# Row sums by small transfers, output bias on VectorE, and one group of nodes normalised inside the last wide layer

## The edit

The four matmuls with `sel` go, and so do VectorE's reads of their results. SyncE moves each half of a group's row sums from one partition to 128 partitions by transfers of 128 elements, eight per group and 32 per batch; VectorE adds the halves later. ScalarE waits for the transfers before it overwrites a buffer of `agg`, and VectorE before it writes the low part of the messages over them. GpSimd's bias and mask products go; VectorE adds the bias and then masks tile by tile. Group 1's sum, variance and normalisation move from inside wide layer 1 to after it.

```diff
-    OUT_AFTER, SUM_AFTER, VAR_AFTER, NORM_AFTER = (18, 20), (21, 25), (22, 26), (24, 28)
+    OUT_AFTER, SUM_AFTER, VAR_AFTER, NORM_AFTER = (18, 20), 21, 22, 25
...
+                for g in range(NG):
+                    sp.wait_ge(agg_ready, b * AGG_ALL + (AGG_L1 + g + 1))
+                    for half in range(2):
+                        at = (half + 1) * C - 1
+                        for c in range(G):
+                            t = g * G + c
+                            sp.dma_start(half_sums[:, half, t:t + 1], agg[at:at + 1, g % 2, c * P:(c + 1) * P],
+                                         allow_slow_non_contiguous=True).then_inc(sums_turned[g % 2], DMA)
...
-                    for c in range(G):
-                        at = (g % 2) * G + c
-                        last = pe.matmul(ps[:, g // 2 * 2, at:at + 1], agg[:, g % 2, c * P:(c + 1) * P], sel[:, :],
-                                         start=True, stop=True)
-                    last.then_inc(rowsum_done, 1)
...
-                act.wait_ge(rowsum_done, b * NG + 1)
+                act.wait_ge(sums_turned[0], DMA * 4 * G * b + DMA * 2 * G)
                 keep_agg(ACC_L1, 2, 2)
...
-                act.wait_ge(rowsum_done, b * NG + 2)
+                act.wait_ge(sums_turned[1], DMA * 4 * G * b + DMA * 2 * G)
                 keep_agg(ACC_L1, 3, 3)
...
                     dve.wait_ge(msg_hi_ready, b * 2 * NG + (layer * NG + g + 1))
+                    if layer == 0 and g >= 2:
+                        dve.wait_ge(sums_turned[g % 2], DMA * 4 * G * (b + 1))
...
-                    dve.wait_ge(rowsum_read, (b + 1) * 2)
+                    for half in range(2):
+                        dve.wait_ge(sums_turned[half], DMA * 4 * G * (b + 1))
+                    link(dve.scalar_tensor_tensor(rowsum[:, :], half_sums[:, 0, :], 1.0, half_sums[:, 1, :],
+                                                  ALU.add, ALU.add))
...
-                post_L1(b, 2, result, seen, grp)
-                post_L1(b, 3, result, seen, grp)
+                for g in range(1, NG):
+                    sum_L1(b, g, result, seen)
+                    layer_norm(b, X_L1, g, xa, yv_L1)
...
-                dve.tensor_mul(yv_L1[g % 2], r, over(grp(mask_b, g))).then_inc(post_read, 1)
+                dve.tensor_add(yv_L1[g % 2], r, boutb[:, :].unsqueeze(1).to_broadcast([P, G, C]))\
+                    .then_inc(post_read, 1)
                 seen(X_L1, g)
-                dve.wait_ge(x1m_ready, b * NG + (g + 1))
-                link(dve.tensor_add(yv_L1[g % 2], yv_L1[g % 2], x1m[:, g * G:(g + 1) * G, :]))
+                for c in range(G):
+                    t = g * G + c
+                    last = dve.scalar_tensor_tensor(yv_L1[g % 2][:, c, :], yv_L1[g % 2][:, c, :], mask[:, b, t:t + 1],
+                                                    xa[:, t, :], ALU.mult, ALU.add)
+                link(last)
...
-                for g in range(NG):
-                    pool.tensor_mul(grp(x1m, g), boutb[:, :].unsqueeze(1).to_broadcast([P, G, C]),
-                                    grp(mask_b, g).unsqueeze(2).to_broadcast([P, G, C])).then_inc(bout_masked, 1)
-                    pool.wait_ge(bout_masked, b * NG + (g + 1))
-                    pool.tensor_add(grp(x1m, g), grp(x1m, g), grp(xa, g)).then_inc(x1m_ready, 1)
```

More of the change, by code:

```diff
@@ L118, in adjacency_stack_kernel @@
         w0last = sb("w0last", [P, HID])
-        sel = sb("sel", [P, 1])
         xo = sb("xo", [P, T, C])
@@ L128, in adjacency_stack_kernel @@
         rowsum = sb("rowsum", [P, T])
+        half_sums = sb("half_sums", [P, 2, T])
         colsum = sb("colsum", [P, T])
@@ L151, in adjacency_stack_kernel @@
                  for i in range(2)]
-        x1m = xb
         x2b = work[:, 0, 0:T * C].rearrange("p (t c) -> p t c", c=C)
@@ L200, in adjacency_stack_kernel @@
         pair_rstd = sem("pair_rstd")
-        rowsum_done = sem("rowsum_done")
-        rowsum_read = sem("rowsum_read")
+        sums_turned = [sem(f"sums_turned{i}") for i in range(2)]
         msg_done = sem("msg_done")
@@ L217, in adjacency_stack_kernel @@
         dinv_set = sem("dinv_set")
-        bout_masked = sem("bout_masked")
-        x1m_ready = sem("x1m_ready")
         x2b_ready = sem("x2b_ready")
@@ L562, in batch @@
                 message(0, 2, w1)
-                pe.wait_ge(rowsum_read, b * 2 + 1)
                 for layer in range(2):
                     for n in range(TILES):
-                        if layer == 0 and n == T:
-                            pe.wait_ge(rowsum_read, b * 2 + 2)
                         if n < T and n % 4 == 0:
@@ L642, in _ @@
             pe.wait_ge(const_loaded, CONSTS * DMA)
-            pe.wait_ge(w0_ready, 2)
+            pe.wait_ge(w0_ready, 1)
             for b in range(B):
@@ L831, in _ @@
             dve.memset(xo[:, :, :], 1.0).then_inc(xo_set, 1)
-            dve.wait_ge(ident_step, 3)
-            dve.tensor_add(sel[:, :], ident[:, C - 1:C], ident[:, P - 1:P]).then_inc(w0_ready, 1)
             dve.wait_ge(const_loaded, CONSTS * DMA)
@@ L966, in batch @@
                     last.then_inc(x1_whole, 1)
[L968 to L972, removed]
+                dve.wait_ge(x1_whole, (b + 1) * NG)
                 def sum_columns(lo, hi):
@@ L1002, in batch @@
                 link(sum_columns(ACT_COLS, T))
-                keep_rowsum(0)
                 zero, safe, keep = tiny[:, 0, :], tiny[:, 1, :], tiny[:, 2, :]
@@ L1038, in batch @@
                             invert_columns()
-                        if layer == 0 and n == 11:
-                            keep_rowsum(1)
                         if layer == 0 and n == 13:
@@ L1044, in batch @@
                             keep_message(m, g, (b1b, b2b)[m])
[L1045 to L1050, removed]
-                post_L1(b, 2, result, seen, grp)
-                post_L1(b, 3, result, seen, grp)
+                        if layer == 1 and n == SUM_AFTER:
+                            sum_L1(b, 0, result, seen)
+                        if layer == 1 and n == VAR_AFTER:
+                            variance(yv_L1[0])
+                        if layer == 1 and n == NORM_AFTER:
+                            normalise(b, X_L1, 0, xa, yv_L1)
+                for g in range(1, NG):
+                    sum_L1(b, g, result, seen)
+                    layer_norm(b, X_L1, g, xa, yv_L1)
                 dve.wait_ge(dinv_ready, b + 1)
@@ L1070, in batch, with sum_L1 @@
                     layer_norm(b, X_L3, g, xb)
-            def sum_L1(b, g, result, seen, grp):
-                mask_b = mask[:, b, :] if isinstance(b, int) else \
-                    mask[:, bass.ds(b, 1), :].rearrange("p a t -> p (a t)")
+            def sum_L1(b, g, result, seen):
                 r = result(X_L1, g, 4 + g % 2)
-                dve.tensor_mul(yv_L1[g % 2], r, over(grp(mask_b, g))).then_inc(post_read, 1)
+                dve.tensor_add(yv_L1[g % 2], r, boutb[:, :].unsqueeze(1).to_broadcast([P, G, C]))\
+                    .then_inc(post_read, 1)
                 seen(X_L1, g)
-                dve.wait_ge(x1m_ready, b * NG + (g + 1))
-                link(dve.tensor_add(yv_L1[g % 2], yv_L1[g % 2], x1m[:, g * G:(g + 1) * G, :]))
-            def post_L1(b, g, result, seen, grp):
-                sum_L1(b, g, result, seen, grp)
-                layer_norm(b, X_L1, g, xa, yv_L1)
+                for c in range(G):
[3 more added lines that the diff above has]
+                link(last)
             def sum_L3(b, g, result, seen, grp):
```

## The program it belongs to

```python
# stage 2, per graph (adj is 2048x2048, x is 2048x64)
h = relu(adj @ (x @ W0 + b0))        # done as (adj @ [x, 1]) @ W0: a narrow product first
h = relu(adj @ (h @ W1 + b1))        # wide layer 0
h = relu(adj @ (h @ W2 + b2))        # wide layer 1
x = layernorm(x + (h @ Wout + bout) * mask)
...
# stage 4
row_sum = sum(adj + I, axis=-1)      # d = row_sum ** -0.5, on rows and columns
```

## Where the time went without the edit

| what | before |
|---|---|
| median time, 3 runs | 2463.45 us (2463.17 to 2465.03) |
| profiled execution | 2464.15 us, span 2461.9 us |
| TensorE matmul busy | 2302.7 us (94%) |
| VectorE busy | 1763.3 us (72%) |
| ScalarE busy | 1400.8 us (57%) |
| GpSimd busy | 846.1 us (34%) |
| second batch, narrow product of stage 2 | 424.5 to 462.4 us, TensorE 37.88 of 37.90 |
| second batch, both wide layers | 462.4 to 561.65 us, TensorE 97.81 of 99.25, VectorE 89.38 |
| second batch, next 38.35 us | TensorE 38.35, VectorE 16.83 |

### Profiler output for the unedited kernel

One profiled execution on the slowest core, in us unless ns is written; L12 is line 12 of the kernel. 1 busy time (PEld: TensorE's weight loads), 2 busy tenths in 40 slices (PEclk: granted clock), 3 DMA queues, 4 the chain that ended last, 5 costly groups with the idle time before them and its releaser, 6 DMA issues. The chain is left out here.

```text
span 2461.9 us, 31940 instructions
## 1 busy us (share of the span) xinstructions
PE 2302.7 (94%) x11576; PEld 1319.6 (54%) x11616; DVE 1763.3 (72%) x3726; ACT 1400.8 (57%) x1730; POOL 846.1 (34%) x665
## 2 busy tenths in 40 slices
PE   6899998999989998899998999889998899988998
PEld 5258452674526745267452774427744277542763
DVE  2989448894588935889369883688836988378884
ACT  6677166671666716666167662666526675266750
POOL 1802327023370234602346023550235503264042
PEclk9999999999999999999999999999999999999999
DMA  8500274002740027300372003720127101371000
GB/s 285 186 1 1 78 235 155 1 1 78 252 137 1 1 95 252 120 1 1 110 253 103 1 14 111 257 86 1 41 96 262 69 1 52 97 267 52 1 1 9
DMA packets 70334, 231.43 MB, mean 94 GB/s; under 512 B 40614, under 2 KB 41508, under 8 KB 48676
## 3 DMA queue, kind: packets, MB, share of 16 engines
q1 hardware_dynamic: 70180, 229.40, 27.4%
HBM read 225.18 MB, written 4.19 MB: 93 GB/s over the span
## 5 line engine op out<-in xcount | busy, mean ns | idle before, releaser
L993 DVE TENSOR_TENSOR adj_lo<-adjT,adj_hi 128x1024 fp32r<-128x1024 f32 x512 | 638.8, 1281 | 67.1 <-PE ps L430 42.3
L735 ACT ACTIVATE adj_hi<-adjT 128x1024 fp32r<-128x1024 f32 x512 | 540.9, 1060 | 200.0 <-PE ps L430 198.2
L428 PE MATMUL ps<-adj_hi,msg_hi 128*128 128x512 f32 x1024 | 412.5, 403 | 11.6 <-DVE adj_lo L993 9.4
L1107 POOL TENSOR_TENSOR rstd<-var,neghalf 128x4 f32<-128x4 f32 (+1 forms) x136 | 146.9, 1080 | 747.9 <-DVE var L853 660.3
L430 PE MATMUL ps<-adj_hi,msg_lo 128*128 128x512 f32 x1024 | 400.1, 391 | 0.0
L429 PE MATMUL ps<-adj_lo,msg_hi 128*128 128x512 f32 x1024 | 399.3, 390 | 0.0
L690 ACT ACTIVATE ps<-ps 128x1024 f32<-128x1024 f32 x256 | 259.3, 1016 | 145.3 <-PE ps L468 145.3
L1124 POOL TENSOR_TENSOR work<-rows,adjT 128x1024 f32<-128x1024 f32 x128 | 302.4, 2363 | 64.1 <-DMA rows<-in_adj 48.1
L895 DVE SCALAR_TENSOR_TENSOR work<-ps,work 128x1024 f32<-128x1024 f32 x256 | 304.0, 1223 | 15.5 <-ACT ps L690 2.2
L709 ACT ACTIVATE work<-ps 128x512 f32<-128x512 f32 x96 | 57.2, 595 | 431.3 <-PE ps L416 368.5
L1166 POOL TENSOR_TENSOR xb<-boutb,mask 128x256 f32<-128x256 f32 x32 | 50.5, 1578 | 724.3 <-DVE msg_lo L998 724.3
(11 more groups left out here) (99 smaller groups left out, 2578.2 us busy)
## 6 DMA issues: line engine op xcount, KB each, us to landing
rows<-in_adj SPq DMA_DIRECT2D x168, 1024.0 KB, 4.9
rows<-in_adj SPq DMA_DIRECT2D x56, 768.0 KB, 4.2
xa<-in_x SPq DMA_DIRECT2D x32, 128.0 KB, 2.5
out_x<-xb SPq DMA_DIRECT2D x32, 128.0 KB, 5.4
adjT<-in_L_gnn_U SPq DMA_DIRECT2D x1, 128.0 KB, 2.8
w<-in_L_gnn_W SPq DMA_DIRECT2D x2, 64.0 KB
b1b<-in_L_gnn_b SPq DMA_DIRECT2D x1, 64.0 KB
b2b<-in_L_gnn_b SPq DMA_DIRECT2D x1, 64.0 KB
```

Of the source, the lines that this page charges most:

```text
L428: pe.matmul(ps[:, g, :], msg_hi[:, k, :], adj_hi[:, h, o, :], start=(k == 0), stop=False)
L735: act.activation(adj_hi[:, n % HI_SLOTS, :, :], piece(n), ACT.Copy).then_inc(hi_ready, 1)
L993: dve.tensor_sub(adj_lo[:, n % LO_SLOTS, :, :], piece(n), adj_hi[:, n % HI_SLOTS, :, :].bitcast(fp32)).then_inc(lo_ready, 1)
```

## Measured

Faster: a run takes 2.2% less time than it did.

The changed kernel takes 2410.36 us (2407.77 to 2413.3), against 2464.14 us for the kernel before, measured beside it: a ratio of 0.978, 95% interval 0.9765 to 0.9799, or 53.8 us less. The forecast was 2438 us with 2424 as its lower end.

What follows compares the result with a forecast made beforehand. TensorE was to bound the wide layers, and the second stage's narrow product, with VectorE's column sums beside it, the part before; 2463 - 26 - 12 + 12 = 2437 us, predicted as 2438, 8 times in 10 between 2424 and 2456.

Steps and rivals of the forecast that it cites:

- Matmuls off TensorE's queue: Before and in the wide layers: four sets of removed matmuls, about 0.8 us each, in 8 batches save 26 us.
- Transfers of the row sums early enough: Before ScalarE overwrites the buffer: eight transfers take 4.6 us to issue, 2 to land, ending near 451 us, just in time.
- The strongest way to a slower kernel: 4-byte transfers at twice the price hold ScalarE's copies and TensorE some 5 us a batch: about 2477 us; slower, 0.09.
- Gain inside the wide layer: GpSimd's masking and group 1's normalisation leave the wide layer: TensorE gains 1.5 us a batch, 12 us in all.
- Tail: After the wide layer: three groups instead of two, the last ending near 576 us; TensorE waits 1.5 us a batch, 12 in all.
- Net: Whole kernel: 2463 - 26 - 12 + 12 = 2437 us.
- the two terms of 12 us: 12 us gained in the wide layer and 12 us lost in the tail, over all batches.

## Looking back

### Why the direction was right and the size wrong

The change takes 53.8 us off, and about half of it, 29.1 us, is the four matmuls per group with the selecting column: with the transfers in their place and nothing else changed the kernel took 2435.15 us against 2464.21. The other 24.8 us come out of the last wide layer. There TensorE works through pieces of six matmuls, 1.36 us each, and each needs one subtraction of VectorE; the forecast began with TensorE setting the pace, and in two stretches VectorE set it. Beside GpSimd's products of bias and mask a subtraction took 1.64 us instead of 1.22, more than a piece lasts, and TensorE lost 1.4 us a batch; under the summing and normalising of group 1 it lost 2.0 us more. Both are gone, 3.4 us in each of eight batches, and the tail, the third stage's product behind the layer, takes back only 0.4 us a batch.

- **Matmuls off TensorE's queue, 26 us forecast: right.** Four sets of them at 0.8 us in eight batches; 29.1 us measured with this part alone, 27.0 of it in the narrow stages and wide layers of the profiles. In the first batch, at a granted clock of 1.00 in both kernels, the narrow stage with three sets fell from 36.16 to 33.59 us, 0.86 a set: TensorE's queue had no gap there, and their time came off whole.
- **Transfers of the row sums early enough: right.** An issue was reckoned at 0.58 us and measured at 0.60 in the median, a landing at 2 us and measured at 2.1. Just in time, as forecast: in the second batch the last of a group's eight landed 0.4 us before ScalarE overwrote the buffer, and in three batches of eight ScalarE waited, 0.3 us at most, inside time in which it had nothing else to do. The strongest way to a slower kernel, transfers at twice that price, did not come. The Trainium skill, page "DMA: Bandwidth & Descriptors", section "Rules for kernel authors", says that a strided or non-contiguous last dimension becomes one descriptor per element. The profile counts packets and not descriptors; 36,865 more for 256 transfers of 128 elements, 144 for each, fit that, with 16 a transfer that no row explains.
- **Gain inside the wide layer, 1.5 us a batch or 12 us: the step that failed.** It measured 3.4 us a batch, 27 us. The forecast put two causes, the slowed subtractions and group 1's work, into one estimate and worked out neither. It took the slowed subtraction as 1.46 us, from a block of twelve of which only eight were slowed by GpSimd; those started 1.62 us apart. Its 1.17 for the free one, from three in a row, was near the 1.14 from start to start. Slowed, VectorE falls behind the piece by 0.26 us each time, and the forecast did not set the two beside each other. For group 1's work it named no price. Put back alone into the changed kernel, that work cost 2.7 us a batch in the layer, and the kernel took 2424.22 us. VectorE has 0.22 us to spare for each piece (1.36 less 1.14), and group 1 follows group 0 by four pieces, 0.9 us, far too few to make room for 3 to 3.5 us of further work.
- **Tail, 12 us lost forecast: also failed, by less.** The forecast had the last group end near 576 us and TensorE wait 1.5 us a batch; it waited 0.17, and the stage grew by 0.39 us, 3 us in all. VectorE now ends its subtractions 2.7 us before the wide layer does, where it was 2.2. The three groups took 15.4 us (4.7, 5.1 and 5.6), not 3 x 5.5; the four narrow operations cost 0.45 us more than the one they replace, not 0.6.
- **Net.** The mechanisms were the ones named; the two terms of 12 us cancelled in the forecast, where they measured 27 against 3: 2463 - 29 - 27 + 3 = 2410 us, below the range.

Two runs show that GpSimd's products and sums slow VectorE, and not any work of GpSimd. With the eight of them a batch put back and their results unused, a subtraction took 1.60 us and TensorE lost 1.5 us a batch in that stretch (2417.44 us in all); with eight memsets there, which only write, it stayed at 1.224 us (2412.19 us). No run parts their reading from their arithmetic. The Trainium skill, page "SBUF — State Buffer", section "Who interferes with whom", states that a VectorE instruction with two inputs in this memory contends with a GpSimd instruction that reads it and not with one that only writes; both runs agree.

### What to carry to other kernels

Small matmuls that only turn or add something stand in TensorE's queue at full price, and transfers of a few bytes can do the same work if nothing needs the result or the buffer for 7 us or so. Where one engine feeds another at nearly its own pace, here 1.14 us where a piece lasts 1.36, work slipped in between is not free; put it where the feeder idles, even just after the layer. Judge what a starved engine loses by the distance between its starts, not by its idle column: before the change the page shows 11.6 us of TensorE's idle time ahead of the first product of a pair, where the two stretches cost 27.

### What the hardware showed beyond that

The narrow stage takes one of several lengths for the same instructions, by the clock that TensorE is granted in it. Here are stretches of that stage, first two batches of the changed kernel with group 1's work put back, then one of the changed kernel with GpSimd memsets added (columns: stretch, its us, busy us and instructions of TensorE, its weight loads, VectorE, ScalarE and GpSimd, granted clock, DMA share, GB/s):

```profile
421.03:456.32 35.29, 35.29 (x159) 13.16 (x159) 32.04 (x82) 25.61 (x31) 3.31 (x4) 0.95 0.04 1
720.58:754.16 33.58, 33.58 (x158) 12.75 (x159) 32.00 (x82) 25.59 (x31) 3.31 (x4) 1.00 0.04 1
```

```profile
1013.67:1050.25 36.58, 36.58 (x159) 13.29 (x159) 32.03 (x82) 25.60 (x31) 3.30 (x4) 0.92 0.04 1
```

At 1.00 the clock is at its higher level, 2.4 GHz, throughout; a mean of 0.95 or 0.92 has a part of the stage at the lower one, 1.2 GHz. The stage comes behind a layer norm for which TensorE waits, 2.45 us in the second batch of the kernel before; why one batch falls and another does not stays open. Between batches of one run the difference is 1.7 us, and the run with GpSimd's products put back had four batches at 1.00 where the changed kernel's profile had one, so some microseconds between runs come from this alone: the eight narrow stages sum to 275.5 us in one profile of the changed kernel's variants and to 283.1 in another.

GpSimd was slowed as well: its sums of 128x256 took 1.60 us beside VectorE's subtractions, and an addition of the same shape 0.73 us in the tail. VectorE's normalising was slowed beside such additions in its turn: of the four operations in the row at 557.80 us, the two beside which an addition ran took 0.71 and 0.76 us, and the other two 0.30.
